# x and the result stored in HBM with the image rows of one remainder of four side by side

## The chip, the cores and the metric

The kernel runs on one core of one Trainium2 chip. The metric is the device time of one execution in microseconds (us). A profile is one such execution taken by the hardware profiler. The engines are PE (TensorE: matmuls, and its weight loads as PEld), DVE (VectorE), ACT (ScalarE), POOL (GpSimd) and SP (SyncE, which here only issues transfers). SPq and ACTq are the two queues on which SP and ACT issue transfers (DMAs); the profile calls them q1 and q10. Both are served by the same 16 DMA engines. HBM is the memory outside the core; SBUF is the memory inside it, 128 lanes (partitions) wide.

## What is computed

x is 16 images of 32 channels, 256 x 256, f32. There are two layers, each `x = x + layer(groupnorm(x))`:

```python
# layer 0: Hartley transform, 64 x 64 central modes mixed over channels, transformed back
X = dht2d(_gn(x));  Xr = flip_periodic(X)                 # both cut to 64 x 64 modes
total = einsum('bixy,ioxy->boxy', (Xc + Xrc) / 2, kernel) + einsum('bixy,ioxy->boxy', (Xc - Xrc) / 2, kernel_rev)
x = x + dht2d(pad(total), is_inverse=True) + bias
# layer 1: signs of activations, signs of weights, 3 x 3 convolution, batch norm, relu
out = conv3x3(sign(_gn(x)), sign(weight))
x = x + relu(out * inv + (beta - running_mean * inv))
```

## The kernel before

The program has four stages, one after the other. `weight_stage` splits the mode weights into two f16 halves. `forward_stage` reads x once, takes the group norm's moments, and transforms over rows (h) and over columns (w); only the central modes are kept. `mix_stage` multiplies the modes over channels. `inverse_stage` reads x a second time, transforms the mixed modes back over h and over w, adds them to x, takes the sign, convolves, and writes the result.

In `forward_stage` the view `xr` gives lane p the rows 2p and 2p + 1 of a channel (2 KB in a row in HBM), and the constant table `bh` holds the cosines and sines for those rows. One load brings four channels, 1 MB, to all 128 lanes.

`inverse_stage` has another layout. An image is cut into 8 chunks (`CHUNKS`, index k) of 32 image rows; a block is 4 neighbouring rows. Lane 32r + c holds, for channel c, the rows with remainder r of four: 8 of them in a chunk (`CB`), 256 columns each, so 8 KB per lane. Tile `y` has a place for each of the 8 chunks of an image, and there are 16 x 8 = 128 chunks in all. The helper `rows` (L868) gives the part of x or of `out` that belongs to one r and one k; a chunk is loaded by four DMAs (L899, one for each r, 32 lanes, 256 KB) and stored by four (L1094).

The work of one chunk is spread over several turns of one loop, written out by hand: `step(at, there)` is called once for each chunk, and `at(n)` is the chunk n turns back. One turn holds

- SP: `raise_rows` of chunk at(1) (L890: an SBUF to SBUF copy of 64 lanes, tile `split` from tile `whole`, shifted by one block; L893 a small second one), then in one turn of eight `load_z` (L883), then `load_x` for the chunk three turns ahead. `load_x` first waits until the store of the chunk that had this place of `y` before has landed (`out_done`, L897). That store is issued by ACT in the same turn.
- PE: `over_w` of at(0) (L1141), `conv` of at(3) (L1169), which waits for the raised rows, and `over_h` (L1127) for an image that comes later.
- DVE: `add_x` of at(0) (L1030, four), `finish` of at(4) and at(3) (L1037, two), `z_low` (L977), `copy_rows` of at(1) (L1045).
- ACT: `sign` of at(1) (L1082), `relu` of at(4) and at(3) (L1088), `z_high` (L1074), `store` of at(5) (L1094).
- POOL: `spread` (L939), three instructions in one turn of eight.

`pipeline` (L212) puts the turns of two images into the body of a hardware loop (`Fori`). A DMA is cut into pieces: one piece is one run of bytes that is contiguous on both sides. The profile counts the pieces as packets, with 16 small ones for the semaphore of each DMA.

Of the kernel before, what the change touches and what calls it, by code (L numbers as in the profile page):

```python
# [35 lines left out]
C, H, W, M = 32, 256, 256, 64  # L36
F0 = 96
# [13 lines left out]
NBLK = H // 4  # L51
CB = 8
# [6 lines left out]
def halves(x):  # L59
    hi = x.astype(np.float16)  # L60
    return hi, (x - hi.astype(np.float64)).astype(np.float16)
# [11 lines left out]
def constants():  # L73
    ang = lambda f, n: 2 * np.pi * ((f * n) % 256) / 256
    p = np.arange(128)
    bh = np.zeros((128, 2, 2, FN), np.float16)
    for q in range(2):
        x = np.zeros((128, PAIRS, 2, 2))
        for i in range(PAIRS):
            for t in range(2):  # L80
                a = PAIRS * t + i
                if a <= 32:
                    x[:, i, 0, t] = np.cos(ang(F0 + a, 2 * p + q))
                    x[:, i, 1, t] = np.round(np.sin(ang(F0 + a, 2 * p + q)), 15)
        bh[:, q, 0], bh[:, q, 1] = halves(x.reshape(128, FN))
    bv = np.zeros((128, 2, 2, 2, V), np.float16)
    for half in range(2):
        th = ang(F0 + np.arange(V)[None], (128 * half + p)[:, None])
        for i, f in enumerate((np.cos, np.sin)):
            bv[:, half, i, 0], bv[:, half, i, 1] = halves(np.round(f(th), 15))  # L90
    u = np.array([i + 1 for i in range(32)] + [63 - i for i in range(31)] + [0])
    th = ang(F0 + u[:, None], np.arange(H)[None])
    x = np.round(np.concatenate([np.cos(th) + np.sin(th), np.cos(th) - np.sin(th)]), 15)
    hi, lo = halves(x)
    none = np.zeros((64, H), np.float16)
    ih = np.stack([np.tile(hi[:64], (2, 1)), np.tile(hi[64:], (2, 1)),
                   np.concatenate([lo[:64], none]), np.concatenate([none, lo[64:]])], 1)
    vc = [32 - d for d in range(32)] + [0]
    vs = [0] + [32 - d for d in range(1, 32)]
    w = np.arange(W)[None]  # L100
    (cos_hi, cos_lo), (sin_hi, sin_lo) = (halves(np.round(f(ang(F0 + np.array(of)[:, None], w)), 15)) for f, of in ((np.cos, vc), (np.sin, vs)))
    assert not cos_lo[0].any()
    iw = np.zeros((128, 2, W), np.float16)
    iw[0:32] = cos_hi[0:32, None]
    iw[32:63, 0] = cos_lo[1:32]
    even = np.arange(W) % 2 == 0
    iw[63] = np.sign(np.round(np.cos(ang(F0, np.arange(W))), 15)) * np.where(even, ROOT2[0], ROOT2[1]) / 1024
    iw[64:96] = sin_hi[:, None]
    iw[96:128, 0] = sin_lo
    c = p % 32  # L110
    of_group = (c[:, None] // 2 == np.arange(G)[None]).astype(np.float32)
    pair = ((c[:, None] // 2 == c[None] // 2) & (p[:, None] // 32 == p[None] // 32)).astype(np.float32) / 2
    return {
        "c_bh": bh.reshape(128, -1), "c_bv": bv.reshape(128, -1), "c_ih": ih.reshape(128, -1),
        "c_iw": iw.reshape(128, -1), "c_eye16": np.eye(128, dtype=np.float16),
        "c_eye_rest": np.diag((p >= 32).astype(np.float16)),
        "c_eye_minus": -np.eye(128, dtype=np.float16),
        "c_eye32": np.eye(128, dtype=np.float32), "c_mean": np.full((128, 128), 1 / 128, np.float32),
        "c_group": of_group, "c_pair": pair,
    }  # L120
# [125 lines left out]
def forward_stage(nc, x, spec, consts, mean_x, xin, load_weights):  # L246
# [4 lines left out]

    NB = x.shape[0]
    JOBS = NB // 2
    xr = x.rearrange("b c (p q) w -> b p c (q w)", q=2)
    with ExitStack() as ctx:
        sb = lambda n, s, d=F32: ctx.enter_context(nc.sbuf_tensor(n, s, d))
        ps = lambda n, s: ctx.enter_context(nc.psum_tensor(n, s, F32))
# [538 lines left out]
def inverse_stage(nc, x, zfreq, out, w1, columns, consts, mean_x, out_scale):  # L796
# [4 lines left out]
    with ExitStack() as ctx:  # L801
# [63 lines left out]
                return j, 1, k + 1  # L865
            return None if last else (j + 1, 0, k + 1)

        rows = lambda t, b, r, k: t[b, :, :, :].rearrange("c (n r) w -> r c n w", r=4)[r][:, k * CB:(k + 1) * CB, :]  # L868

        with nc.Block() as block:  # L870
            @block.sync
# [324 lines left out]
def layouts(x, w0, bias0, w1, gamma, beta, run_mean, run_var):  # L1196

    per_lane = lambda a: np.ascontiguousarray(np.tile(a, (4, 1)))
    return {"x": np.ascontiguousarray(x), "w0": np.ascontiguousarray(w0),
            "w1": per_lane(w1.transpose(1, 0, 2, 3).reshape(C, C * 9)),  # L1200
            "columns": per_lane(np.stack([v.reshape(C) for v in (bias0, gamma, beta, run_mean, run_var)], 1))}


def build(nc, x, w0, w1, columns, out, consts):
# [5 lines left out]
    with ExitStack() as ctx:  # L1210
        mean_x = ctx.enter_context(nc.sbuf_tensor("mean_x", [128, NB, G], F32))
        out_scale = ctx.enter_context(nc.sbuf_tensor("out_scale", [128, 1], F32))
        w_stored = [ctx.enter_context(nc.semaphore(f"w_stored{i}")) for i in range(W_PLACES)]
        w_in = [ctx.enter_context(nc.semaphore(f"rows_in{i}")) for i in range(2)]
        with nc.sbuf_tensor("w_piece", [128, W_PLACES, 2, 4 * M * C * C // 128], F16) as w_piece:
            weight_stage(nc, w0, w_pairs, w_row0, consts, out_scale, w_piece, w_stored)
            with nc.sbuf_tensor("x_or_w", [128, C * 512], F32) as x_or_w:
                xin = x_or_w[:, :].rearrange("p (k c w) -> p k c w", k=UNITS, c=UC)

                w_16 = x_or_w[:, :].bitcast(F16).rearrange("p (i s o a b) -> p i s o a b", i=2, s=2, o=C, a=4)  # L1220

                def load_weights(sp, ch, i):

                    if isinstance(ch, int) and ch == 0:
                        for place in range(W_PLACES):
                            sp.wait_ge(w_stored[place], 16 * len(range(place, W_PIECES, W_PLACES)))
                    for side in range(2):
                        for q in range(4):
                            sp.dma_start(w_16[q:128:4, i, side, :, :, :].rearrange("i o a b -> i (o a b)"),
                                         w_pairs[side, ch, QW[q], :, :]).then_inc(w_in[i], 16)  # L1230

                forward_stage(nc, x, spec, consts, mean_x, xin, load_weights)
                mix_stage(nc, w_16, w_in, load_weights, w_row0, spec, zfreq, consts)
        inverse_stage(nc, x, zfreq, out, w1, columns, consts, mean_x, out_scale)
# [16 lines left out]
```

## Time and profile before

| | us |
|---|---|
| median of 3 runs | 2192.3 |
| lowest, highest | 2186.76, 2197.13 |
| the profiled execution | 2189.97 |
| its span | 2188.0 |

| stage (from the page's 40 slices and the lines' first starts) | about, us |
|---|---|
| weights | 0 to 100 |
| forward | 100 to 900 |
| mixing | 900 to 1140 |
| inverse | 1140 to 2188 |

Over the span DVE is busy 80%, PE 67%, ACT 59%, POOL 34%; the 16 DMA engines move 552.99 MB in 423347 packets. Such shares are averages over four stages with different limits. What a change in one stage is worth has to be read inside that stage, from the engine that is never idle there and from what ends its few waits. The DMA engines are no engine of the page's first part: their load stands in the row of slices marked DMA, and in the two last columns of a table of windows.

### The profile page before, as it was taken

The page shows a single profiled execution, that of the slowest core. Times are in us where ns is not written, and L with a number is a line of the kernel's source. Part 1 is how long each engine was busy: PE and PEld are TensorE (multiplying, and loading weights), DVE is VectorE, ACT ScalarE, POOL GpSimd, SP SyncE. Part 2 cuts the span into 40 slices and gives each one's busy share as a digit, 9 for nine tenths or more (in the row PEclk, how much of TensorE's full clock was granted, in tenths as well). Part 3 has the DMA queues.
Part 4 walks back from the last instruction along what each step waited for, and adds up shares of the span by engine and source line. Part 5 has one row for each costly group of instructions (what it writes and reads, how often), then busy time and mean ns, then how long its engine had stood idle before and what let it go on. Part 6 is the DMA issues. An engine that isn't in the chain of part 4 may idle for free. (4 is left out here: it accounts for less than half of the span.)

```text
span 2188.0 us, 63281 instructions
## 1 busy us (share of the span) xinstructions
PE 1469.5 (67%) x25430; PEld 1060.6 (48%) x25430; DVE 1758.8 (80%) x2753; ACT 1300.1 (59%) x1187; POOL 742.2 (34%) x308
## 2 busy tenths in 40 slices
PE   0046666656565665444876888788787888878885
PEld 0036655656565665434874444444444444434442
DVE  7699988989898994111238999899898989989986
ACT  1477767777777774001224666566566667656765
POOL 0078877878787884000002101111110111121000
PEclk9987776777778777555788999999999989999988
DMA  7976656556565655887239999999999999999999
GB/s 310 364 240 194 213 186 205 179 191 206 176 204 189 204 179 199 238 284 251 78 127 176 297 326 312 305 294 323 280 328 287 332 297 302 313 278 325 323 315 281
DMA packets 423347, 552.99 MB, mean 253 GB/s; under 512 B 34720, under 2 KB 331808, under 8 KB 420000
## 3 DMA queue, kind: packets, MB, share of 16 engines
q1 hardware_dynamic: 278688, 405.61, 61.8%
q10 hardware_dynamic: 144384, 143.31, 20.8%
q8 instruction: 223, 3.65, 0.7%
q14 instruction: 52, 0.43, 0.1%
HBM read 346.56 MB, written 168.96 MB: 236 GB/s over the span
## 5 line engine op out<-in xcount | busy, mean ns | idle before, releaser
L428 POOL TENSOR_TENSOR g_lo<-x_or_w,g_hi 128x2048 f16<-128x2048 f32 x128 | 519.5, 4080 | 1.0 <-ACT g_hi L461 1.0
L1169 PE MATMUL c_ps<-whole,taps 128*32 128x512 bf16 x3120 | 417.8, 398 | 109.5 <-DMA split<-whole 97.6
L1169 PE MATMUL c_ps<-split,taps 128*32 128x512 bf16 (+2 forms) x3168 | 418.5, 392 | 0.0
L1030 DVE SCALAR_TENSOR_TENSOR y<-w_ps,out_scale,y 128x512 f32<-128x512 f32 x512 | 359.2, 739 | 68.8 <-PE w_ps L1141 59.0
L939 POOL TENSOR_TENSOR zin<-z_raw,nothing 128x1024 f16<-128x1024 f16 (+1 forms) x45 | 147.2, 3299 | 725.9 <-DMA z_raw<-zfreq 725.9
L1082 ACT ACTIVATE whole<-y,cut_now 128x2048 bf16<-128x2048 f32 x128 | 256.6, 2005 | 215.9 <-DVE y L1030 142.0
L1088 ACT ACTIVATE act_out<-c_ps,bn_shift,inv 128x1024 f32<-128x1024 f32 x256 | 306.0, 1196 | 120.8 <-PE c_ps L1169 78.9
L1037 DVE SCALAR_TENSOR_TENSOR y<-act_out,cols,y 128x1024 f32<-128x1024 f32 x256 | 340.1, 1329 | 26.1 <-ACT act_out L1088 18.3
L1141 PE MATMUL w_ps<-iw,zrow 128*128 128x256 f16 (+1 forms) x2048 | 294.2, 285 | 44.7 <-issue 29.5
L523 PE MATMUL y_ps<-bh,g_hi 128*128 128x68 f16 x4096 | 296.8, 224 | 38.9 <-issue 23.9
L340 DVE BATCH_NORM_STATS2 st<-x_or_w 128x6 f32<-128x512 f32 x512 | 309.6, 677 | 10.8 <-DMA x_or_w<-x 10.5
L448 ACT ACTIVATE x_or_w<-x_or_w,shift,rstd 128x1024 f32<-128x1024 f32 x256 | 297.0, 1238 | 21.1 <-POOL shift L419 21.1
L523 PEld LDWEIGHTS y_ps<-bh,g_hi 128*128 128x128 f16 x4096 | 286.7, 119 | 44.5 <-issue 26.5
L523 PE MATMUL y_ps<-bh,g_lo 128*128 128x68 f16 x2048 | 292.3, 224 | 0.0
L1169 PEld LDWEIGHTS c_ps<-whole,taps 128*32 128x32 bf16 x3120 | 141.1, 98 | 292.1 <-issue 143.9
L1141 PEld LDWEIGHTS w_ps<-iw,zrow 128*128 128x128 f16 (+1 forms) x2048 | 183.1, 101 | 172.8 <-issue 84.7
L523 PEld LDWEIGHTS y_ps<-bh,g_lo 128*128 128x128 f16 x2048 | 240.4, 119 | 0.0
L461 ACT CAST g_hi<-x_or_w 128x1024 f16<-128x1024 f32 (+1 forms) x128 | 181.5, 1468 | 0.0
L509 PE MATMUL st_ps<-mv,avg 128*128 128x4 f32 x128 | 30.3, 307 | 219.9 <-DVE mv L345 201.1
L355 DVE TENSOR_TENSOR var<-dev 128x4 f32<-128x4 f32 x64 | 173.2, 2706 | 0.0
L1169 PEld LDWEIGHTS c_ps<-split,taps 128*32 128x32 bf16 (+1 forms) x3168 | 151.1, 99 | 19.4 <-issue 11.8
L1127 PE MATMUL h_ps<-ih,zin 128*64 128x256 f16 x1952 | 132.4, 279 | 38.6 <-DVE zrow L977 37.7
(78 smaller groups left out, 1832.2 us busy)
## 6 DMA issues: line engine op xcount, KB each, us to landing
x_or_w<-x SPq DMA_DIRECT2D x128, 1024.0 KB, 5.4
y<-x SPq DMA_DIRECT2D x512, 256.0 KB, 6.9
out<-y ACTq DMA_DIRECT2D x512, 256.0 KB, 7.1
x_or_w<-w_pairs SPq DMA_DIRECT2D x64, 512.0 KB, 7.4
split<-whole SPq DMA_DIRECT2D x96, 258.0 KB, 8.1
s<-spec SPq DMA_DIRECT2D x64, 260.0 KB, 4.6
wt<-w SPq DMA_DIRECT2D x8, 2048.0 KB, 22.8
w_pairs<-w_piece SPq DMA_DIRECT2D x16, 1024.0 KB, 4.1
```

Of the source, the lines that this page charges most:

```text
L340: ins = nc.vector.bn_stats(st[:, c, :], xin[:, k, c, :])
L355: nc.vector.tensor_tensor(var[:, :], dev[:, :], dev[:, :], ALU.mult).then_inc(chain, 1)
L428: nc.gpsimd.tensor_tensor(g_lo[:, k % 2, half_of(h), :], xin[:, k, half_of(h), :], g_hi[:, k % 2, half_of(h), :], ALU.subtract).then_inc(l ...
L448: ins = nc.scalar.activation(xin[:, k, c, :], xin[:, k, c, :], ACT.Identity, bias=shift[:, k, g:g + 1], scale=rstd[:, k, g:g + 1])
L461: nc.scalar.copy(g_hi[:, k % 2, c, :], xin[:, k, c, :]).then_inc(hi_act, 1)
L523: ins = nc.tensor.matmul(y_ps[half_unit][:, c, FN * h:FN * h + FN], g[:, k % 2, ch, w0:w0 + 128], bh[:, q, l, :], start=at == 0, stop=at = ...
L1030: nc.vector.scalar_tensor_tensor(out=s, in0=w_ps[q % 2][:, :, :], scalar=out_scale[:, :], in1=s, op0=ALU.mult, op1=ALU.add).then_inc(y_don ...
L1037: nc.vector.scalar_tensor_tensor(out=s, in0=act_out[:, q, :, :], scalar=cols[:, 0:1], in1=s, op0=ALU.add, op1=ALU.add).then_inc(o_done, 1)
L1082: nc.scalar.activation(whole[:, at:at + CB, 1:1 + W], y[:, k, :, :], ACT.Sign, bias=cut_now[:, i:i + 1]).then_inc(signed, 1)
L1088: nc.scalar.activation(act_out[:, q, :, :], c_ps[q][:, :, :], ACT.Relu, bias=shift[:, :], scale=inv[:, :]).then_inc(relu_done, 1)
L1141: ins = nc.tensor.matmul(w_ps[q % 2][:, c, :], zrow[0:rows_of[l], i, l, h0:h0 + 4, :].rearrange("v h c -> v (h c)"), iw[0:rows_of[l], l, : ...
L1169: ins = nc.tensor.matmul(c_ps[q][32 * r:32 * r + 32, to:to + m, :], taps[lanes, r, kx, :], tile[lanes, b:b + m, kx:kx + W], start=kx == 0, ...
```

## The change

x is handed to the kernel, and the result handed back, as [image, channel, r, n, column] instead of [image, channel, row, column], where the image row is 4n + r. The reordering on both ends is done outside the timed program. The helper `rows` now takes a slice of eight neighbouring n, so that the 8 KB of a lane lie in a row in HBM. Before, they were eight pieces of 1 KB, 4 KB apart. The same 256 KB are moved by each DMA, the same lanes hold the same values, and the innermost run that the program gives for each lane of L899 and L1094 is now 2048 f32 instead of 256. Neighbouring lanes are 256 KB apart in HBM before and after.

In `forward_stage` lane p takes the (2p)th and (2p + 1)th row of the new order: the same addresses and the same 2 KB pieces as before, holding other image rows. The table `bh` is computed for those rows. No instruction is added, taken away or moved on any engine.

```diff
@@ constants()
+    row_of = lambda m: 4 * (m % NBLK) + m // NBLK
-                    x[:, i, 0, t] = np.cos(ang(F0 + a, 2 * p + q))
-                    x[:, i, 1, t] = np.round(np.sin(ang(F0 + a, 2 * p + q)), 15)
+                    x[:, i, 0, t] = np.cos(ang(F0 + a, row_of(2 * p + q)))
+                    x[:, i, 1, t] = np.round(np.sin(ang(F0 + a, row_of(2 * p + q))), 15)
@@ forward_stage
-    xr = x.rearrange("b c (p q) w -> b p c (q w)", q=2)
+    xr = x.rearrange("b c r n w -> b c (r n) w").rearrange("b c (p q) w -> b p c (q w)", q=2)
@@ inverse_stage
-        rows = lambda t, b, r, k: t[b, :, :, :].rearrange("c (n r) w -> r c n w", r=4)[r][:, k * CB:(k + 1) * CB, :]
+        rows = lambda t, b, r, k: t[b, :, :, :].rearrange("c r n w -> r c n w")[r][:, k * CB:(k + 1) * CB, :]
@@ layouts
-    return {"x": np.ascontiguousarray(x), "w0": np.ascontiguousarray(w0),
+    return {"x": np.ascontiguousarray(x.reshape(*x.shape[:2], NBLK, 4, W).transpose(0, 1, 3, 2, 4)), "w0": np.ascontiguousarray(w0),
@@ kernel
-    return r.results[0]["out"]
+    return np.ascontiguousarray(r.results[0]["out"].transpose(0, 1, 3, 2, 4)).reshape(x.shape)
```

## Rows read from the trace of the kernel before

**Rows 1.** The page: busy tenths of DVE and of the DMAs in 40 slices.
```profile
DVE  7699988989898994111238999899898989989986
...
DMA  7976656556565655887239999999999999999999
```

**Rows 2.** Busy us of each engine by stretch; last: clock share, DMA share, GB/s.
```profile
core 0: us, PE busy (x) PEld busy (x) DVE busy (x) ACT busy (x) POOL busy (x), PEclk, DMA share, GB/s
1200.00:1300.00 100.00, 84.97 (x1084) 46.17 (x1084) 94.97 (x112) 69.99 (x54) 9.25 (x3) 0.97 1.09 306
1300.00:2100.00 800.00, 655.26 (x8213) 357.05 (x8212) 723.83 (x820) 522.93 (x405) 122.31 (x36) 0.95 1.08 308
1601.71:1608.69 6.98, 5.88 (x82) 3.32 (x81) 6.91 (x10) 5.10 (x4) 0.00 (x0) 1.00 1.10 316
```

**Rows 3.** DVE in one turn of the inverse stage: start, us, instruction (x2: two merged).
```profile
1601.71 0.68 DVE L1045 COPY split<-whole 64x2048 bf16<-64x2048 bf16 x1
1602.32 1.27 DVE L1037 SCALAR_TENSOR_TENSOR y<-act_out,cols,y 128x1024 f32<-128x1024 f32 x1
1603.51 0.14 DVE L1051 COPY cut_now<-cut 128x1 f32 x1
1603.58 1.39 DVE L1030 SCALAR_TENSOR_TENSOR y<-w_ps,out_scale,y 128x512 f32<-128x512 f32 x2
1605.04 1.28 DVE L1037 SCALAR_TENSOR_TENSOR y<-act_out,cols,y 128x1024 f32<-128x1024 f32 x1
1606.24 1.21 DVE L977 SCALAR_TENSOR_TENSOR zrow<-h_ps,zrow 96x1024 f16<-96x1024 f32 x1
1607.38 1.40 DVE L1030 SCALAR_TENSOR_TENSOR y<-w_ps,out_scale,y 128x512 f32<-128x512 f32 x2
```

**Rows 4.** Waits of DVE, PE and SP's queue, 1200 to 2160: us in total, times, longest.
```profile
DVE y L1030 <- PE w_ps L1141: 55.7, 39, 7.7
DVE y L1037 <- ACT act_out L1088: 11.7, 29, 1.9
DVE y L1030 <- DMA y<-x: 8.1, 12, 2.0
DVE zrow L977 <- ACT zrow L1074: 7.5, 4, 2.6
...
PE c_ps L1169 <- DMA split<-whole: 97.6, 67, 4.3
PE w_ps L1141 <- issue: 29.5, 5, 6.8
...
SPq L899 <- DMA out<-y: 326.3, 85, 12.1
```

**Rows 5.** DVE's waits at one start of the loop's body, in brackets with their releaser.
```profile
1668.04 1.60 DVE L1030 SCALAR_TENSOR_TENSOR y<-w_ps,out_scale,y 128x512 f32<-128x512 f32 x2 [4.72 <-PE w_ps L1141]
...
1673.46 1.22 DVE L977 SCALAR_TENSOR_TENSOR zrow<-h_ps,zrow 96x1024 f16<-96x1024 f32 x1 [2.63 <-ACT zrow L1074]
...
1677.14 1.28 DVE L1037 SCALAR_TENSOR_TENSOR y<-act_out,cols,y 128x1024 f32<-128x1024 f32 x1 [0.53 <-ACT act_out L1088]
...
1680.12 1.28 DVE L1037 SCALAR_TENSOR_TENSOR y<-act_out,cols,y 128x1024 f32<-128x1024 f32 x1 [0.38 <-ACT act_out L1088]
```

**Rows 6.** DMA issues of the page: count, KB each, median us to landing.
```profile
x_or_w<-x SPq DMA_DIRECT2D x128, 1024.0 KB, 5.4
y<-x SPq DMA_DIRECT2D x512, 256.0 KB, 6.9
out<-y ACTq DMA_DIRECT2D x512, 256.0 KB, 7.1
...
split<-whole SPq DMA_DIRECT2D x96, 258.0 KB, 8.1
```

**Rows 7.** DMA queues of the page: packets, MB, share of 16 engines.
```profile
q1 hardware_dynamic: 278688, 405.61, 61.8%
q10 hardware_dynamic: 144384, 143.31, 20.8%
```

**Rows 8.** Windows: 16 KB pieces; 2 KB pieces; x loads alone; last stores (columns as Rows 2).
```profile
10.00:40.00 30.00, 0.00 (x0) 0.00 (x0) 27.16 (x7) 0.00 (x0) 0.00 (x0) 1.00 1.00 429
300.00:900.00 600.00, 376.20 (x8075) 359.02 (x8078) 518.18 (x1132) 417.04 (x437) 444.21 (x190) 0.76 0.59 192
1157.00:1169.00 12.00, 6.35 (x78) 5.09 (x80) 11.44 (x20) 3.84 (x4) 2.58 (x2) 0.67 1.15 207
2180.00:2188.00 8.00, 0.00 (x0) 0.00 (x0) 0.00 (x0) 0.00 (x0) 0.00 (x0) 0.50 0.82 219
```

**Rows 9.** Issues on SP's queue beside the turn of Rows 3: start, us of issuing.
```profile
1599.88 2.25 SPq L899 DMA_DIRECT2D y<-x  x4
1602.24 0.48 SPq L890 DMA_DIRECT2D split<-whole  x1
1606.15 2.96 SPq L899 DMA_DIRECT2D y<-x  x4
1609.22 0.47 SPq L890 DMA_DIRECT2D split<-whole  x1
```

**Rows 10.** The wait for instructions at the starts of the forward stage's loop body.
```profile
PE y_ps L523 <- issue: 23.9, 5, 5.3
```

## The prediction

> **What bounds the kernel now.** Read the page's slices first [rows 1]. In the last 17 of 40, the inverse stage, DVE stands at 8 or 9 and the DMAs at 9 in every one. Before that, the DMAs are at 5 to 7 in the forward stage, whose transfers the change doesn't touch. So everything is decided in the inverse stage, and two resources look full there. The table of windows tells them apart [rows 2]. From 1300 to 2100 ACT runs 405 instructions, four to a turn, so these are 101 turns of 7.9 us. One turn without a wait lasts 6.98 us, and DVE is busy for 6.91 of it [rows 2, 3]: DVE sets the shortest turn, and nothing in the change makes it shorter. The DMAs have a share of 1.08 (above 1 because pieces in flight overlap): a queue that is never empty.
>
> What DVE waits for is the next view [rows 4]. From 1200 to 2160 it waits 55.7 + 11.7 + 8.1 + 7.5 = 83.0 us. Only 8.1 of it are put down to a DMA; most is a wait for PE's `w_ps`. But PE itself waits 97.6 us, 67 times, for `split`, the raised rows (conv stands between the two halves of `over_w` on PE), and this copy takes 8.1 us from issue to landing [rows 6]. It is issued on SP's queue behind the four x loads [rows 9], and these are held by SP until a store has landed: 326.3 us of waiting in 85 waits [rows 4]. So there is a loop over five turns: raised rows, conv, relu, finish, store, load, next raised rows. It has three transfers in it, 8.1, 7.1 and the issuing of the loads, in 5 x 6.98 = 35 us.
>
> Not all 83.0 us belong to that loop. Where the hardware loop starts its body anew, DVE waits 4.72 + 2.63 + 0.53 + 0.38 = 8.3 us in a row [rows 5], and PE waits there for "issue", 29.5 us in 5 times [rows 4]: it has no instructions yet. Five of these are 41 us. **83 - 41 = 42 us** are left for the transfers.
>
> **The change, part by part.** *Pieces.* A load or a store of 256 KB falls from 256 pieces to 32. With 512 loads and 512 stores, q1 should fall from 278688 packets to 278688 - 512 x 224 = 164000, and q10 from 144384 to 29696 [rows 7].
>
> *Time per piece.* Time of an engine for one piece = 16 x share x bytes / rate. From [rows 8]: 16 KB pieces 16 x 1.00 x 16384 / 429000 = 0.611 us; 2 KB pieces 0.59 and 192 give 0.101. In the mix of the inverse stage, taking all as 1 KB pieces, 1.08 and 308 give 0.057 [rows 2]. The line through 1 KB and 16 KB is 0.037 us per further KB, so 8 KB cost about 0.316 us where eight pieces cost 0.459. This is an estimate, with a lower bound of nothing saved and an upper one of 0.459 - 0.306 = 0.153, an 8 KB piece at the 16 KB pieces' full rate.
>
> *Per turn.* Four loads and four stores are 2048 pieces of 1 KB, 128 per engine: 7.35 us; after, 16 pieces: 5.06 us. That is 2.3 us less of the 1.08 x 7.9 = 8.5 us of DMA work in a turn, or 27%. If landing times shrink by as much, the raised rows land after 5.9 us instead of 8.1, 2.2 earlier. That is more than the mean wait of PE for them (97.6 / 67 = 1.46 us), less than the longest (4.3). The load of x and the store get some 1.8 us earlier each, and these add up along the loop of five turns. I take **four fifths of the 42 us: 33 us**. The bounds are 0 (the waits hang on something else) and 42.
>
> *Loop starts.* The wait for instructions is 29.5 / 5 = 5.9 us each with the DMAs full and 23.9 / 5 = 4.8 in the forward stage with the DMAs at 0.59 [rows 8, 10]. Instructions come by the same engines, so I take 1.1 us each: **5 us**, from 0 to 5 x 3.
>
> *The end.* After the last engine has finished, stores alone run for the last 8 us, at share 0.82 and 219 GB/s [rows 8]: 0.061 us per KB, 0.49 for eight against 0.316. Part of the 8 us is the landing of the last one. **2 us**, from 0 to 3.
>
> *Issuing.* The four x loads take 2.25 to 2.96 us to issue, about 0.6 each with 256 pieces; the raised rows take 0.48 with 64 [rows 9]. So issuing hardly goes by pieces. What is above half a microsecond I read as a full ring. I count nothing, and it can only be a gain.
>
> *The forward stage.* Same addresses, same 1 MB and 2 KB pieces; the table `bh` has the same size and the sum over rows doesn't care for their order. Nothing. If I am wrong there, 800 us of other work are affected, but there is no row for it.
>
> **Sum:** 33 + 5 + 2 = 40. The profiled execution took 2189.97 (span 2188.0), so 2150; the median of the runs stands 2.3 us above it: **2152 us**. What is late next is DVE itself (6.98 a turn) and the 4.8 us at each loop start.
>
> **What a page says against it.** The loads of x alone, with no store beside them, run at 207 GB/s with the DMAs at 1.15 [rows 8]: 0.091 us for 1 KB, far above the 0.057 of the mix and the line. So something other than the cost of a piece holds them: each such load writes 32 neighbouring lanes with 16 engines. The Trainium skill, page "SBUF — State Buffer", section "Door 1: The DMA port swizzle", says that 32 neighbouring lanes reach only 8 of the 16 ports, for at most about 218 GB/s. The trace's 207 and the stores' 219 agree with that. By the page, x loads would gain 5% and no more, and a kernel held by them would stay where it is.
>
> **The rivals.**
> *A, the lanes hold the loads (0.20).* Longer pieces then cost a load as much as before (207 GB/s), and only the stores in the mix get cheaper. For it: 0.091 against 0.057. Against it: in the mix the total is 308, up to 316 in the turn of [rows 2], well over 207, since a load and a store share an engine's time and only one of them writes lanes. Half of the 2.3 us, 1.15, is gained per turn, the raised rows land 1.1 us earlier against a mean wait of 1.46, some 55% of the 42 us go: 23, with 2 at the loop starts. 2190 - 25 + 2 = 2167.
> *B, no change (0.12).* DVE and PE wait for each other and the transfers are merely busy. For it: only 8.1 us of DVE's waits end at a DMA [rows 4]. Against it: 67 of PE's. 2191.
> *C, slower (0.10).* The raised rows now stand in line with pieces of 8 KB. Per engine they are four pieces of about 4 KB on q1; if the engines take turns between q1 and q10, each of the four waits for one store piece: 0.316 instead of 0.057, so 1.0 us more for each of the 128. If the DMAs' queues stay full, PE waits some 67 to 128 us more, and as 42 of 97.6 us of such waiting reached DVE, 29 to 55 us arrive there, less what is gained elsewhere: about 2190 + 28 = 2218. For it: this copy is already what PE waits for. Against it: a queue that is emptier by 27% seldom has a store waiting. It decides from the point where the landing time of `split<-whole` rises above 8.1 us. The Trainium skill ("DMA: Bandwidth & Descriptors", section "Queues, rings and completion order") says the engines do alternate between queues packet by packet; no row here shows the turns.
> *D, the pieces stay 1 KB (0.03).* The packets of q10 would stay at 144384. Against it: 16 KB runs are moved as such at 429 GB/s [rows 8]. 2192.
>
> **How the numbers follow.** The forecast has 0.55. About 0.5% (11 us) is what a measurement of this kernel can tell from no change, so faster means below 2181. The forecast lies there almost wholly, A for five sixths: 0.70 faster, 0.20 the same (B, D, the rest of A), 0.10 slower (C). The range: all 42 us, 15 at the loop starts and 3 at the end would give 2132; I go to 2122, since the 0.26 us by which DVE's mean busy time per turn (723.83 / 101 = 7.17) exceeds 6.91 may also owe something to the traffic. At the top 2194 takes in B and D and leaves out C.
>
> **What would show it.** Packets of 164000 and 29696. DMA share in the inverse stage near 0.85 to 0.9 instead of 1.08 (slices at 8 or 9 instead of 9 throughout), with GB/s up by 3 to 5%. Landing of `split<-whole` near 6, of `y<-x` and `out<-y` near 5. PE's wait for `split` below 25 us instead of 97.6, DVE's waits near 45 instead of 83, most of them at loop starts. More turns of 6.98 us, and none shorter. The forward stage to the microsecond as before. If A is right, the x loads alone (before the first turn) still run at 207 to 218 GB/s, and `y<-x` lands little earlier than 6.9. If C is right, `split<-whole` lands later than 8.1 while the packets have fallen. If landing times fall as told and the time doesn't, then the step from PE's wait to DVE's is wrong.

## The result, and the profile after

| | before | after |
|---|---|---|
| median of 6 runs, us | 2193.61 | 2173.74 |
| lowest, highest | 2186.76, 2200.04 | 2169.95, 2179.1 |
| the profiled execution | 2189.97 | 2177.82 |

The ratio is 0.9922, with a 95% interval of 0.9897 to 0.9946: about 17 us (20 by these medians) faster, where 40 were forecast. The profiled execution of after is one of its slower ones, so its trace shows 12 us of the gain. The sign was right and the time lies inside the range, but the gain is less than half of the forecast, and one step of the mechanism, the landing of the raised rows, went the other way.

The page of the changed kernel: slices (compare [rows 1]), queues (compare [rows 7]) and issues (compare [rows 6]).

```profile
DVE  7699989989898995111238999799898989989986
...
DMA  7975656556565655787237999999999999999999
...
q1 hardware_dynamic: 164000, 405.61, 59.7%
q10 hardware_dynamic: 29696, 143.31, 18.9%
...
x_or_w<-x SPq DMA_DIRECT2D x128, 1024.0 KB, 5.3
y<-x SPq DMA_DIRECT2D x512, 256.0 KB, 6.7
out<-y ACTq DMA_DIRECT2D x512, 256.0 KB, 6.6
...
split<-whole SPq DMA_DIRECT2D x96, 258.0 KB, 8.5
```

The packets are those of the prediction to the last one. But loads and stores land only 0.2 and 0.5 us sooner, and the raised rows land 0.4 us *later*. The table of windows (compare [rows 2] and [rows 8]) shows what the DMAs gained. The columns are busy us of PE, PEld, DVE, ACT and POOL, then the granted clock as a share, the DMA share and GB/s.

```profile
1300.00:2100.00 800.00, 663.98 (x8257) 358.24 (x8252) 727.37 (x828) 527.20 (x407) 122.71 (x36) 0.94 1.00 310
...
300.00:900.00 600.00, 383.54 (x8171) 366.33 (x8175) 519.87 (x1134) 417.56 (x438) 444.25 (x190) 0.74 0.59 192
```

The share fell from 1.08 to 1.00, and there are 102 turns where there were 101 (408 loads of x instead of 405). The bytes of a turn are fixed, so GB/s rises only as the turns get shorter. The DMAs are still at 9 in every slice of the stage. The waits (compare [rows 4]) moved as little. The lines are engine and line, who it waited for, us in total, times, longest, from 1200 to 2150 (the kernel now ends 12 us sooner, so this is about the stretch that ran to 2160 before):

```profile
DVE y L1031 <- PE w_ps L1142: 52.5, 36, 8.2
DVE y L1031 <- DMA y<-x: 10.8, 10, 3.8
DVE y L1038 <- ACT act_out L1089: 7.6, 25, 1.2
DVE zrow L978 <- ACT zrow L1075: 4.7, 3, 2.6
...
PE c_ps L1170 <- DMA split<-whole: 89.4, 53, 4.7
PE w_ps L1142 <- issue: 29.3, 5, 7.4
...
SPq L900 <- DMA out<-y: 341.1, 86, 10.9
```

DVE's waits fell from 83.0 to 75.6 us (with one end at 2160 for both it would be 83.0 and 77.5) and PE's for the raised rows from 97.6 to 89.4. The wait for instructions at the loop starts did not move (29.5, 29.3), and the end after DVE's last instruction went from 8.0 to 7.5 us.

### The profile page after: what moved, and what is told of

It is laid out like the page before. It is cut to its first block and busy times, and to the rows that moved or that the text cites. A ratio compares the mean times of both kernels' runs of the same rounds, so it can differ in the third digit from the quotient of the medians.

```text
span 2175.8 us, 63281 instructions
## 1 busy us (share of the span) xinstructions
PE 1485.3 (68%) x25430; PEld 1072.8 (49%) x25430; DVE 1758.1 (81%) x2753; ACT 1299.0 (60%) x1187; POOL 743.9 (34%) x308
## 5 line engine op out<-in xcount | busy, mean ns | idle before, releaser
L1170 PE MATMUL c_ps<-whole,taps 128*32 128x512 bf16 x3120 | 417.8, 398 | 96.8 <-DMA split<-whole 89.4
L1142 PE MATMUL w_ps<-iw,zrow 128*128 128x256 f16 (+1 forms) x2048 | 297.3, 286 | 46.1 <-issue 29.3
```

Source lines behind the costliest of these rows:

```text
L1142: ins = nc.tensor.matmul(w_ps[q % 2][:, c, :], zrow[0:rows_of[l], i, l, h0:h0 + 4, :].rearrange("v h c -> v (h c)"), iw[0:rows_of[l], l, : ...
L1170: ins = nc.tensor.matmul(c_ps[q][32 * r:32 * r + 32, to:to + m, :], taps[lanes, r, kx, :], tile[lanes, b:b + m, kx:kx + W], start=kx == 0, ...
```

## The experiments

Times are ratios to the kernel before, with 95% intervals. `x_again` is a second copy of x that the host lays out. Lines are those of the changed kernel, unless the text says before.

**1 and 2. Each half of the change alone.** `e1_loads_only` keeps the new order of x and stores the result in the old one; `e2_stores_only` is the kernel before with stores in the new order.

```diff
 # e1: stores back to pieces of 1 KB
-  nc.scalar.dma_start(rows(out, 2 * j + i, r, k), y[32 * r:32 * r + 32, k, :, :])
+  nc.scalar.dma_start(rows_old(out, 2 * j + i, r, k), y[32 * r:32 * r + 32, k, :, :])
 # e2: before, stores in pieces of 8 KB
-  nc.scalar.dma_start(rows(out, 2 * j + i, r, k), y[32 * r:32 * r + 32, k, :, :])
+  nc.scalar.dma_start(rows_new(out, 2 * j + i, r, k), y[32 * r:32 * r + 32, k, :, :])
```

> Half of the change: x in the new order (loads of 32 pieces of 8 KB), the result in the old one (stores of 256 pieces of 1 KB). Theory P (pieces: each saves the same time whether it is loaded or stored): half of the gain of the change, 0.9922 for both, so 0.996, landing of y<-x about 6.8, DMA share in 1300 to 2100 about 1.04. Theory L (lanes: 32 neighbouring lanes hold the loads): the loads gain nothing, 0.999 to 1.0, share 1.07. Theory T (the raised rows stand in turn with store pieces of 8 KB): the raised rows land sooner than the 8.5 us of the whole change, near 8.0, and this half is as good as the whole or better.

> The other half: stores of 8 KB pieces, loads of 1 KB pieces. Theory P: 0.996. Theory L: nearly the whole gain, 0.992 to 0.994, landing of out<-y near 6.6. Theory T: the raised rows land later than 8.1 us, near 8.8 to 9, and the time is 1.0 or above.

Measured: 1.0168 (1.0131 to 1.0206) and 1.0169 (1.0131 to 1.0207). No theory had expected the first. Either half of a change that gains 0.8% loses 1.7%. First two landing views of the kernel before, of its stores and of its raised rows. Then e1 and e2, each with its window from 1300 to 2100, the landing times over the whole run of the stores (e1) and of the raised rows (e2), and waits from 1200 to 2130:

```profile
DMA to landing us min/median/max: 2.7/7.1/11.9
DMA to landing us min/median/max: 3.1/8.1/11.3
```

```profile
1300.00:2100.00 800.00, 647.05 (x7871) 347.63 (x7871) 694.05 (x789) 503.26 (x388) 123.37 (x36) 0.92 1.02 296
DMA to landing us min/median/max: 2.7/6.7/17.6
SPq L901 <- DMA out<-y: 325.3, 49, 13.3
DVE y L1032 <- DMA y<-x: 31.9, 23, 4.9
```

```profile
1300.00:2100.00 800.00, 646.86 (x7845) 348.16 (x7842) 695.75 (x786) 500.11 (x387) 121.57 (x36) 0.91 1.05 294
DMA to landing us min/median/max: 3.1/10.9/15.8
PE c_ps L1170 <- DMA split<-whole: 112.6, 59, 8.8
```

In e1 the loads have an eighth of the pieces they had before, and yet the turns get longer (296 GB/s instead of 308). The median store lands in 6.7 us, but the worst takes 17.6 (11.9 before), and from 1300 to 2100, 43 of its 387 stores take more than 12 us, where none did before. SP waits 6.6 us on average for each store that it waits for (325.3 / 49), against 317.1 / 82 = 3.9 before in the same stretch. All that stands behind this wait on SP's queue is issued later: DVE waits 31.9 us for x (6.0 before), and PE 104.9 us for the raised rows (91.0 before), though that copy itself lands in 7.8 us, sooner than before (8.3; medians of the 258 KB ones from 1300 to 2100). The stores are pieces of 1 KB beside loads of 8 KB.

In e2 it is the other way: pieces of 8 KB on the store's queue, and the queue with 1 KB loads and 4 KB raised rows falls behind, with a median of 10.9 us for the raised rows (8.1 before) and 7.9 for the loads (6.9 before), as its theory T said. So the queue with the smaller pieces falls behind: this is rival C's mechanism, working on more than the raised rows. That the cause is turns is argued and not shown, as no view shows the turns themselves. The Trainium skill, page "DMA: Bandwidth & Descriptors", section "Queues, rings and completion order", says that an engine alternates between its queues packet by packet, but a packet there is typically some 9 to 17 descriptors, not one piece as in the profile's count. The landing times agree with queues that alternate; how many pieces one turn holds, no run here shows.

**3. Other sizes.** `e9_pieces_4k` has pieces of 4 KB in both directions (two per lane), `e11_stores_4k` loads of 8 KB and stores of 4 KB.

```diff
 # both sides in e9, the stores alone (as rows_out) in e11
-  rows = lambda t, b, r, k: t[b, :, :, :].rearrange("c r n w -> r c n w")[r][:, k * CB:(k + 1) * CB, :]
+  rows = lambda t, b, r, k: t[b, :, :, :, :].rearrange("c r (h k s) w -> r k c h s w", h=2, s=4)[r][k]
```

> The changed kernel with pieces of 4 KB in loads and stores (two per lane), about the size of a piece of the raised rows. Theory T (the engines take turns between the two queues piece by piece, whatever their size, so that small pieces beside large ones fall behind): the raised rows land sooner than with 8 KB, 8.0 us or less instead of 8.5, and the time is as good as the change's or better, 0.988 to 0.992. Without it: 4 KB pieces cost slightly more than 8 KB ones each, the time lies between before and after, 0.993 to 0.995.

> The changed kernel with loads of 8 KB and stores of 4 KB pieces. With 8 and 1 KB this was 1.7% slower than before. Theory T: a store gets half the turn of a load instead of one eighth, so the time lies between, near 1.000 (0.996 to 1.006), with the longest store landing above 12 us. Without it (the 1 KB stores were slow in themselves): within 0.3% of the change's 0.992.

Measured: 0.9880 (0.9847 to 0.9913) and 0.9931 (0.9905 to 0.9956). With 8 and 4 KB the worst store of the middle stretch lands after 12.5 us and the time is near the change's own: if turns are the cause, half a turn costs far less than an eighth. With 4 KB on both sides the raised rows did not land sooner (median 8.5 for the 258 KB ones in the middle stretch, as with 8 KB), and PE waited as long for them (78.6 us from 1200 to 2100, against 78.9). The time is as good as with 8 KB; that it is better isn't shown, since the intervals overlap. So the expectation of the turns held for the time and failed for the landing. Between loads and stores a factor of eight in the piece costs 1.7%, and a factor of two nothing that can be told; beyond 4 KB longer pieces bring nothing.

**4. The width of a transfer.** `e3_lanes128_8k` makes one DMA of 1 MB over all 128 lanes out of four, and `e4_lanes128_1k` does so with pieces of 1 KB.

```diff
-  for r in range(4):
-      sp.dma_start(y[32 * r:32 * r + 32, k, :, :], rows(x, 2 * j + i, r, k)).then_inc(x_in[k], 16)
+  sp.dma_start(y[:, k, :, :], rows(x_again, 2 * j + i, k)).then_inc(x_in[k], 16)
 # the stores in the same way; e3: x_again and out are [image, r, channel, n, column]
```

> Loads of the inverse stage and stores as one DMA of 1 MB over all 128 lanes instead of four of 32 lanes, pieces of 8 KB as in the changed kernel; the inverse stage reads x from a second copy in an order that allows it, the forward stage is the changed kernel's. Theory L: the loads alone (before the first turn) run at 380 GB/s or more instead of some 215, the DMA share in 1300 to 2100 falls from 1.00 to 0.85 or less, the raised rows land under 7 us, time 2140 or less (0.975). Theory P: the rate of loads alone stays near 215 to 250, and the time within 0.5% of 0.992.

> As the run over 128 lanes, but the second copy of x and the result are laid out so that a lane's eight rows are pieces of 1 KB, 8 KB apart. Theory L: the loads alone run at 330 GB/s or more, and the time is within 0.5% of the 8 KB run over 128 lanes, both better than the change. Theory P: the loads alone near 207 GB/s, time as before, 1.0.

Measured: 0.9769 (0.9733 to 0.9805) and 0.9848 (0.9809 to 0.9887). Both beat the change. The loads of x alone, before the first turn, decide between the theories. Same window for the changed kernel, e2 (pieces of 1 KB over 32 neighbouring lanes, as before), e3 and e4, then a shorter one of e4 that holds nothing but loads of x:

```profile
1150.00:1160.00 10.00, 1.40 (x14) 1.20 (x16) 9.77 (x11) 1.02 (x1) 6.92 (x3) 0.67 1.03 222
```
```profile
1150.00:1160.00 10.00, 1.88 (x18) 1.59 (x20) 9.71 (x13) 0.50 (x1) 6.25 (x3) 0.64 1.14 205
```
```profile
1150.00:1160.00 10.00, 3.02 (x30) 2.20 (x24) 9.89 (x25) 2.71 (x3) 7.41 (x3) 0.67 0.96 397
```
```profile
1150.00:1160.00 10.00, 2.14 (x22) 1.80 (x24) 9.68 (x14) 0.18 (x1) 5.99 (x3) 0.55 0.96 309
1150.00:1157.00 7.00, 0.00 (x0) 0.00 (x0) 6.82 (x8) 0.00 (x0) 5.99 (x3) 0.57 1.03 327
```

Read the last two columns. Over 32 neighbouring lanes, pieces of 8 KB run at 222 GB/s, and pieces of 1 KB ran at 207 [rows 8]. Over 128 lanes they run at 397 and 309 (327 in the shorter window). Theory L has the rates and e3's time nearly right, but its signs in the mix came only in part: e3's share fell to 0.92 and not to 0.85, its raised rows land after 7.9 us and not under 7, and e4 is 0.8% behind e3 and not within 0.5%. So the width gains some 1.5% with either piece (1 to 0.9848, 0.9922 to 0.9769), and the piece some 0.8% with either width. But one DMA instead of four is also less to issue, which the next run takes out.

**5. The same four DMAs, other lanes.** `e12_lanes_spread` has four DMAs of 32 lanes and 8 KB pieces, each over every fourth lane.

```diff
-  sp.dma_start(y[32 * r:32 * r + 32, k, :, :], rows(x, 2 * j + i, r, k)).then_inc(x_in[k], 16)
+  sp.dma_start(y[q:128:4, k, :, :], rows(x_again, 2 * j + i, k)[q:128:4, :, :]).then_inc(x_in[k], 16)
 # the stores in the same way
```

> The changed kernel's four DMAs of 32 lanes and 8 KB pieces, loads and stores, but each DMA takes every fourth lane (q, q + 4, ...) instead of 32 neighbours (second copy of x as in the 128-lane run). Number of DMAs, lanes, pieces and bytes are those of the changed kernel; only which lanes stand in one DMA differs. Theory L (32 neighbouring lanes are too few ways into the lanes' memory): x loads alone at 380 GB/s or more, share in 1300 to 2100 near 0.92, time as the 128-lane run within 0.5%: 0.977. Theory N (one DMA instead of four is what the 128-lane run gained by): x loads alone at 221 GB/s and 0.992 as the change.

Measured: 0.9722 (0.9689 to 0.9756), the fastest of all that compute the whole result. A shorter window of the loads alone; the window and the issues of 1300 to 2080; PE's wait for the raised rows over the whole run; SP's and DVE's waits from 1200 to 2110:

```profile
1150.00:1157.00 7.00, 0.00 (x0) 0.00 (x0) 6.96 (x12) 0.00 (x0) 5.98 (x3) 0.57 0.93 331
1300.00:2080.00 780.00, 669.81 (x8391) 356.90 (x8388) 741.75 (x846) 535.61 (x414) 133.52 (x36) 0.96 0.94 325
...
y<-x_again SPq DMA_DIRECT2D x419, 256.0 KB, 5.1
out<-y ACTq DMA_DIRECT2D x419, 256.0 KB, 5.0
split<-whole SPq DMA_DIRECT2D x79, 258.0 KB, 6.6
...
PE c_ps L1170: 8.1, 7
...
SPq L900 <- DMA out<-y: 325.6, 100, 7.6
...
DVE y L1031 <- PE w_ps L1142: 26.0, 15, 5.4
DVE y L1038 <- ACT act_out L1089: 4.0, 11, 1.2
```

Number of DMAs, lanes in each, pieces and bytes are the changed kernel's. So are the addresses in HBM: in x and in its second copy the channels of one r lie 256 KB apart, and lanes q, q + 4, ... of the second copy are the same 32 runs of 8 KB, at the same places of the image, that the changed kernel gives to one r. What differs is which lanes they go to, that the loads read a second tensor, and the order in which the four stores of a chunk are issued.

The loads alone go from 222 to 331 GB/s (less than the expected 380). The landing times that the prediction gave (6, 5 and 5 us) nearly come true here: 6.6, 5.1 and 5.0. PE waits 8.1 us for the raised rows instead of 82.7 (the same view of the changed kernel), DVE 30.0 instead of 75.6. So what held the transfers of the changed kernel is *which* 32 lanes stand in one DMA. The rule of the Trainium skill, page "SBUF — State Buffer", section "Door 1: The DMA port swizzle", which the prediction cited as a voice against, agrees with the trace: 32 neighbouring lanes stay near its 218 GB/s (222, a little above it), and lanes spread over all 128 go far beyond (331).

**6. Do the waits hang on the DMAs at all?** `e5_small_loads` loads one row of eight after the first image, so most of the loaded bytes are left out.

```diff
+  some = CB if not wait else 1
-  sp.dma_start(y[32 * r:32 * r + 32, k, :, :], rows(x, 2 * j + i, r, k))
+  sp.dma_start(y[32 * r:32 * r + 32, k, 0:some, :], rows(x, 2 * j + i, r, k)[:, 0:some, :])
```

> The changed kernel, but after the first image each load of the inverse stage brings one row of eight (a piece of 1 KB per lane), so that 7 of 8 loaded bytes are left out. It asks how much of DVE's and PE's waits hang on the DMAs at all. If the 42 us of waits that I put down to transfers do, PE's waits for the raised rows fall under 20 us and DVE's waits to the loop starts' 40, time 2130 to 2145 (0.975). If the waits hang on the engines' own order, time within 0.5% of the change's. The wait for instructions at the loop starts (29 us in 5 in both kernels) falls to 24 if it is the DMAs' load that makes it, and stays at 29 if not.

Measured: 0.9674 (0.9638 to 0.9710), 2116 us. The raised rows land in 4.4 us. The window from 1300 to 2080 (its share is 0.75), and DVE's and PE's waits from 1200 to 2090:

```profile
1300.00:2080.00 780.00, 679.17 (x8568) 359.12 (x8569) 753.55 (x865) 542.15 (x421) 126.75 (x35) 0.98 0.75 207
...
DVE y L1032 <- PE w_ps L1143: 14.8, 13, 2.6
DVE y L1039 <- ACT act_out L1090: 1.3, 6, 0.3
...
PE w_ps L1143 <- issue: 16.2, 5, 3.7
```

Of DVE's 83 us, 16 are left, where 40 were expected to stay. Even the wait for instructions at the loop starts fell from 29.5 to 16.2 us in 5 times. So the waits do hang on the transfers, and more of them than the 42 us that the prediction gave to them. The time, some 76 us below before, is an estimate of what a change to the loads alone can gain at most in this order of work.

**7. Or is it SP's order?** In the kernel before and after, SP waits for a store of the same turn and holds the next raised rows behind that. `e6_ahead2_after`, `e7_ahead2_before` and `e8_ahead2_lanes128` load x two turns ahead instead of three, so that SP waits for the store of the turn before.

```diff
-  if k + 3 < CHUNKS:
-      load_x(j, i, k + 3, wait=not first)
+  if k + 2 < CHUNKS:
+      load_x(j, i, k + 2, wait=not first)
 # and range(2) for range(3) in front of the loop
```

> The changed kernel with the x loads two turns ahead instead of three, so that SP waits for the store of the turn before and not for that of the same turn, and the raised rows behind it on SP's queue are issued as soon as they are there. Theory Q (SP's order holds the raised rows, not their transfer): SP's wait for out<-y falls from 341 us below 100, PE's wait for split below 40, time 2145 (0.98). Theory L alone (only the lanes' transfers count): the raised rows still land after 8.5 us and PE still waits some 85 us, time 0.99 to 0.995. A third way: x arrives too late with only two turns, DVE's wait for x (10.8 us) rises above 60, slower than before.

> The kernel before with the same: loads two turns ahead. Theory Q: the same gain of some 30 us, 0.986, and the change on top of it (the run before this one) is worth its 0.8% or less. If the gain of the change is all in the wait of SP for the stores, the change is worth nothing here: both runs within 0.3%.

> 128 lanes and 8 KB pieces together with loads two turns ahead. If the two causes are separate (width of a transfer, order on SP's queue), this is the fastest: 2120 (0.967). If the 128-lane transfers have already taken the waits for the raised rows away (PE's waits for them are no more in its three longest), the order on SP gains nothing more: within 0.3% of 0.977.

Measured: 0.9893 (0.9859 to 0.9928), 0.9977 (0.9955 to 1.0000) and 0.9784 (0.9754 to 0.9814). In e6 SP's waits for stores are nearly gone, the raised rows land in 7.5 us, and PE's waits for them are no more among its three longest, and yet the time is the change's, within the intervals. The waits have another name now (1200 to 2090):

```profile
SPq L891 <- ACT whole L1083: 169.4, 68, 9.0
SPq L900 <- DMA out<-y: 22.8, 27, 2.3
DVE y L1031 <- DMA y<-x: 31.9, 20, 4.5
DVE y L1031 <- PE w_ps L1142: 25.7, 10, 5.3
```

DVE waits 31.9 us for x itself. The DMAs are still full (0.99), and what they can't deliver in time is x instead of the raised rows. So the first two signs of theory Q came and its time of 0.98 did not: the order on SP's queue decides who waits, and not how long. The third way that was named, x too late, came in part (31.9 us, not 60), without making it slower. The change is worth 0.9893 / 0.9977 = 0.9916 here too, the same 0.8% as with three turns ahead. Over 128 lanes the shorter lead gains nothing (0.9784 against 0.9769), as the last sentence of its expectation said.

## Why the prediction was wrong

**What held.** The inverse stage decides, and DVE's usual turn is its floor: from one chunk's first copy on DVE to the next, the median is 6.98 us before and after and in every other run but e1 and e2 (7.33 and 7.41). What the versions differ in is how many turns come late. The forward stage kept its share (0.59) and its 192 GB/s. The packets were right. Landing times of nearly 6, 5 and 5 us do remove PE's wait, as was said: e12 has 6.6, 5.1 and 5.0, 8.1 us of that wait, and 0.9722.

**What was too careful.** With those landing times the sum promised 40 us, and e12 gains 61. DVE's waits fell by 53 us there, more than the 42 that were left for the transfers. The 41 us for the loop starts were one start's waits taken five times, and most of them hang on the transfers too (e5 leaves 16 us of all of DVE's waits, e12 30). So two sizes of the sum were off in opposite directions. Had this one been right and the next one not, the forecast would have been further from the measured 17 to 20 us: part of its nearness is luck.

**What failed: the term "time per piece", and with it the 2.3 us per turn.** It drew a line through 0.057 us for 1 KB, from the crowded mix, and 0.611 us for 16 KB, from loads over 128 lanes with nothing beside them, and read 8 KB off as 0.316. The first end holds the crowding of the mix, and the second does not. The line therefore took the crowding to be a cost per piece that longer pieces make vanish. By the prediction's own formula (16 x share x bytes / rate), the runs give:

| us of an engine | 1 KB | per 8 KB in 1 KB pieces | one piece of 8 KB | saved |
|---|---|---|---|---|
| 128 lanes, loads alone (e4 in its window 1150 to 1157: 1.03, 327; e3: 0.96, 397) | 0.052 | 0.413 | 0.317 | 23% |
| 32 neighbours, loads alone ([rows 8], and e2 the same: 1.14, 205; after: 1.03, 222) | 0.091 | 0.728 | 0.608 | 16% |
| the mix of the inverse stage ([rows 2]; after) | 0.057 | 0.459 | 0.423 | 8% |

The 0.316 is right for a piece that nothing crowds (0.317). In the mix it is 0.423, the saving 0.036 instead of 0.143 us per 8 KB. So of the DMA work per turn not 2.3 but some 0.6 us went: 8.5 us (1.08 x 7.9) became 1.00 x 800 / 102 = 7.8. With 0.6 for 2.3, the 33 us for DVE's waits become 33 x 0.6 / 2.3 = 9; they fell by 7.4 in the profiled pair, whose times differ by 12 us. What the lanes hold back shows in e12, with the same pieces: its mix costs 16 x 0.94 x 8192 / 325000 = 0.379 us a piece, its work per turn is 0.94 x 780 / 105 = 7.0 us, 18% below before, and the landing times fell by 19, 26 and 30%. So in e12 landing times fell by more than the work, and in the changed kernel, with 8% less work, by 3 and 7% for loads and stores and not at all for the raised rows.

**The landing of the raised rows.** It was to fall to 5.9 us and rose to 8.5. The likely reason is that the shorter queue (some 8%) met rival C's mechanism, a small piece beside stores of 8 KB (e2), but e9, with 4 KB in the stores, did not bring it down. C was right that this copy would land later, and its point of decision was passed; it was wrong that the time follows: PE's waits for it fell from 97.6 to 89.4 us all the same. Nor did C name the case where its mechanism costs most: where only one side has long pieces, 1.7% go.

**Loop starts.** 5 us were forecast, none came. In e5, at share 0.75, the wait is 3.2 us each, but between 0.89 and 1.08 it follows no order of the share: 25.0 us in 5 at 0.94 (e12), 29.1 at 0.89 (e8), 26.4 at 1.07 (e7), 34.7 at 1.05 (e2), 29.3 at 1.00 (after). What sets it stays open. The term read one number each from two different loop bodies as the effect of the share.

**The rivals.** A was the nearest. Its reason, the 32 neighbouring lanes, is shown by e12, where the DMAs, their pieces and their HBM addresses stay. Its time of 2167 lies nearest to 2173.74, though its working (loads gain nothing, stores all) isn't what happened: alone, loads went from 207 to 222 GB/s, and half the change is no half of the gain. The argument put against A, that the mix ran at 308 and so the lanes couldn't bind, was wrong: e12 runs the mix at 325 with a share of 0.94, so the lanes did bind there. How a load and a store share them, no run shows. B fell, since the waits do hang on the transfers (e5), and D, since the packets fell.

**What stays open.** Why the raised rows land no sooner with 4 KB pieces than with 8 KB (8.5 both) isn't settled, nor whether the engines' turns are what makes the queue with small pieces fall behind. No run reads the second copy of x over neighbouring lanes, so a part of e12's gain by the copy's own place in HBM is not excluded, though e12's addresses within the image are the changed kernel's, and its stores, which have no copy, land in 5.0 us instead of 6.6. Every fourth lane with pieces of 1 KB was not tried.

## What to carry to other kernels

Before you count what longer pieces save, look at one kind of transfer running alone. If its rate is about half of what another reaches with comparable pieces, something other than the piece holds it, here the 32 neighbouring lanes. The longer pieces alone gained 0.8%, and spreading the lanes gained another 2% on top (0.9922 to 0.9722). A price for a contended resource must be read from a contended row at both ends of the line. And change piece sizes on both queues together: with pieces eight times smaller than the other's, a queue falls behind.

## What was unexpected in the hardware

- Two queues with unlike pieces (8 KB and 1 KB) ran at 294 and 296 GB/s in total, less than with 1 KB on both (308) or 8 KB on both (310), and cost 1.7% whichever side had the long ones; with 8 and 4 KB nothing of that was left (0.9931).
- 32 lanes in one DMA run alone at 222 GB/s as neighbours and at 331 as every fourth, with the same pieces, HBM addresses in the image and number of DMAs.
- The wait for instructions at the start of a hardware loop's body was 4.7 to 6.9 us on PE with the DMAs at 0.89 to 1.08, in no order of the share, and 3.2 at 0.75 (each a mean of 5 in one trace).
